# A coupled recurrence with a feed-forward network: the linear terms of an RK4 step regrouped on GpSimd, the square on ScalarE

## The edit

The linear terms of a step are expanded into fixed multiples of p, r0 (clipped), r1, r2 and r3. GpSimd computes them in nine operations per step, six of them 64 to 128 elements wide, and four with a broadcast operand, where it did sixteen of 32 elements before. ScalarE makes the square (one ACTIVATE per stage) instead of VectorE, and drops the p_drive, p_decay and most p_part copies. VectorE loses the squares and the two r_acc operations; in every stage its order is now t_low, base, t_low, cubic. GpSimd's hid_lo goes from slots 5 and 6 (counted from 0, ahead of the stage's operations) to slots 4 and 6 (behind them). p_factors, r0_factors and r1_factors are constants, set once.

```diff
@@ -54,10 +54,37 @@
 
 AQ = [A[3], A[0], A[1], A[2]]
 
-BASE = [float(np.float32(AQ[0] / a)) for a in A[:3]]
-
-BASE_EXCESS = BASE[0] + 2 * BASE[1] + 2 * BASE[2] - 1
-assert float(np.float32(BASE_EXCESS)) == BASE_EXCESS
+def f32(v):
+    return float(np.float32(v))
+
+
+E = [a * EPSILON for a in A[:3]]
+Z = [a * EPSILON * BETA for a in A[:3]]
+
+
+KEEP = [1 - Z[0]]
+KEEP += [1 - Z[1] * KEEP[0]]
+KEEP += [1 - Z[2] * KEEP[1]]
+
+
+CUBIC = [f32(AQ[0] + AQ[0] / A[0]), AQ[1], AQ[2], f32(AQ[3] + 2)]
+R0_TO_1 = f32(AQ[0] / A[1] - E[0] * AQ[0])
+R0_TO_2 = f32(AQ[0] / A[2] + Z[1] * E[0] * AQ[0])
+R1_TO_2 = -E[1] * AQ[1]
+R1_TO_3 = f32(1 + Z[2] * E[1] * AQ[1])
+R2_TO_3 = f32(2 - E[2] * AQ[2])
+
+
+R0_TO_3 = 1 - Z[2] * Z[1] * E[0] * AQ[0] - (
+    (R1_TO_3 - Z[2] * E[1] * AQ[1]) * (CUBIC[0] - AQ[0])
+    + (R2_TO_3 + E[2] * AQ[2]) * (R0_TO_1 + E[0] * AQ[0])
+    + (CUBIC[3] - AQ[3]) * (R0_TO_2 - Z[1] * E[0] * AQ[0]))
+assert abs(f32(R0_TO_3) - R0_TO_3) < 1e-9
+
+
+P_FACTORS = [-KEEP[0], -KEEP[1], -KEEP[2], 1 + P_SELF]
+R0_FACTORS = [R0_TO_2, R0_TO_3, P_FROM[0] * AQ[0]]
+R1_FACTORS = [R1_TO_3, P_FROM[1] * AQ[1]]
 
...
@@ -345,28 +373,22 @@
                     act.activation(half(t_full[:, :], x), half(r[:, i, :], x), ACT.Tanh,
                                    scale=AQ[i] / S).then_inc(tfull_ready[i][x], 1)
 
-                c = A[i] * EPSILON
                 src = r[:, i, :]
                 if i == 0:
                     act.wait_ge(rclip_ready, now)
                     src = r_clip[:, :]
-                if i < 3:
-                    act.activation(p_drive[:, i, :], src, ACT.Copy,
-                                   scale=c * AQ[i]).then_inc(pdrive_ready[i], 1)
-                    if i:
-                        act.wait_ge(pnext_ready[i], now)
-                    else:
-                        act.wait_ge(p_ready, now)
-                    act.activation(p_decay[:, i, :], p[:, i, :], ACT.Copy,
-                                   scale=c * BETA).then_inc(pdecay_ready[i], 1)
-                act.activation(p_part[:, i, :], src, ACT.Copy,
-                               scale=P_FROM[i] * AQ[i]).then_inc(ppart_ready[i], 1)
-                if i == 0:
-                    act.activation(p_part[:, 4, :], p[:, 0, :], ACT.Copy,
-                                   scale=P_SELF).then_inc(pself_ready, 1)
+                act.activation(q_sq[:, i, :], src, ACT.Square,
+                               scale=(AQ[i] / 3) ** 0.5 * AQ[i] / S).then_inc(sq_ready[i], 1)
                 if i == 1:
-                    act.wait_ge(push_ready[0], now)
+                    act.wait_ge(rest_ready, now)
+                    act.wait_ge(base_ready[0], now)
                     q_high(now, at)
+                if i == 2:
+                    act.activation(p_from[:, 0, :], src, ACT.Copy,
+                                   scale=P_FROM[2] * AQ[2]).then_inc(pfrom2_ready, 1)
+                if i == 3:
+                    act.activation(p_from[:, 1, :], src, ACT.Copy,
+                                   scale=P_FROM[3] * AQ[3]).then_inc(pfrom3_ready, 1)
 
             def ffn(c, j, n, s, had, gate, down):
                 if down and s == 3:
@@ -639,6 +661,7 @@
                               ALU.mult).then_inc(scales_step, 1)
 
             dve.wait_ge(cond_in, 16)
+            dve.wait_ge(drive_set, KT)
             dve.wait_ge(scales_step, 6)
             for x in range(2):
                 dve.tensor_scalar(half(r[:, 0, :], x), half(q_cond[:, :], x), S / AQ[0], None,
@@ -671,66 +694,44 @@
                                          scalar=AQ[0] / S, in1=q_parts[:, bass.ds(at, SW)],
                                          op0=ALU.mult, op1=ALU.subtract).then_inc(qlo_ready, 1)
 
-            def stage(s, now, at, first):
+            def stage(s, now, at, u_at, first):
                 i = s % 4
                 src = r_clip[:, :] if i == 0 else r[:, i, :]
 
-                def square():
+                def cubic():
+
+                    dve.wait_ge(sq_ready[i], now)
+                    dve.scalar_tensor_tensor(out=f_slot, in0=q_sq[:, i, :], scalar=CUBIC[i], in1=src,
+                                             op0=ALU.subtract, op1=ALU.mult,
+                                             reverse0=True).then_inc(fq_ready[i], 1)
+
+                def base():
 
                     if i:
                         dve.wait_ge(r_ready[i][1], now)
+                    if i == 0:
+                        dve.wait_ge(p_ready, now)
+                        in0, scale, in1 = p[:, :], -1.0, track[:, bass.ds(u_at, SW)]
+                    elif i == 1:
+                        dve.wait_ge(rest_ready, now)
+                        in0, scale, in1 = r_clip[:, :], R0_TO_1, p_terms[:, 0, :]
+                    elif i == 2:
+                        dve.wait_ge(r0rest_ready, now)
+                        in0, scale, in1 = r[:, 1, :], R1_TO_2, r0_rest[:, 0, :]
                     else:
-                        dve.wait_ge(rclip_ready, now)
-                    dve.scalar_tensor_tensor(out=q_sq[:, i, :], in0=src,
-                                             scalar=-AQ[i] * (AQ[i] / S) ** 2 / 3, in1=src, op0=ALU.mult,
-                                             op1=ALU.mult).then_inc(sq_ready[i], 1)
-
-                def cubic():
-                    dve.wait_ge(sq_ready[i], now)
-                    dve.scalar_tensor_tensor(out=f_slot, in0=q_sq[:, i, :], scalar=AQ[i],
-                                             in1=src, op0=ALU.add, op1=ALU.mult).then_inc(fq_ready[i], 1)
-
-                def rest():
-
-                    if i < 3:
-                        dve.wait_ge(push_ready[i], now)
-                        in0, scale, in1 = r_clip[:, :], BASE[i], push[:, i, :]
-                    else:
-
-                        dve.wait_ge(accpush_ready, now)
-                        in0, scale, in1 = r[:, 3, :], 2.0, acc_push[:, :]
+                        dve.wait_ge(r1rest_ready, now)
+                        in0, scale, in1 = r[:, 2, :], R2_TO_3, r1_rest[:, 0, :]
                     dve.scalar_tensor_tensor(out=base_slot, in0=in0, scalar=scale, in1=in1,
-                                             op0=ALU.mult, op1=ALU.add).then_inc(bpush_ready[i], 1)
-
+                                             op0=ALU.mult, op1=ALU.add).then_inc(base_ready[i], 1)
 
                 if i == 0:
                     clip(now, first)
-                    t_low(i, 0, now)
-                    square()
-                    t_low(i, 1, now)
-                    rest()
-                    cubic()
-                elif i < 3:
-                    square()
-                    t_low(i, 0, now)
-                    rest()
-                    t_low(i, 1, now)
-                    cubic()
-                    if i == 2:
-                        dve.scalar_tensor_tensor(out=r_acc[:, 0, :], in0=r_clip[:, :],
-                                                 scalar=-BASE_EXCESS, in1=r[:, 1, :], op0=ALU.mult,
-                                                 op1=ALU.add).then_inc(acc1_ready, 1)
-                        q_low(now, at)
-                else:
-                    dve.wait_ge(acc1_ready, now)
-                    dve.scalar_tensor_tensor(out=r_acc[:, 1, :], in0=r[:, 2, :], scalar=2.0,
-                                             in1=r_acc[:, 0, :], op0=ALU.mult,
-                                             op1=ALU.add).then_inc(acc2_ready, 1)
-                    square()
-                    t_low(i, 0, now)
-                    cubic()
-                    t_low(i, 1, now)
-                    rest()
+                t_low(i, 0, now)
+                base()
+                t_low(i, 1, now)
+                cubic()
+                if i == 2:
+                    q_low(now, at)
 
             def next_r(s, now):
                 i = s % 4
@@ -738,7 +739,7 @@
                     dve.wait_ge(prod_ready[i][x], now)
                     if x == 0:
                         dve.wait_ge(fq_ready[i], now)
-                        dve.wait_ge(bpush_ready[i], now)
+                        dve.wait_ge(base_ready[i], now)
                     dve.tensor_reduce(half(r[:, (i + 1) % 4, :], x), terms[x], AX.X,
                                       ALU.add).then_inc(r_ready[(i + 1) % 4][x], 1)
 
@@ -790,7 +791,7 @@
                     if recur:
                         if s_ == 4:
                             now = after
-                        stage(s_, now, at if s_ % 4 == 2 else None, first and s_ == 0)
+                        stage(s_, now, at if s_ % 4 == 2 else None, now * SW, first and s_ == 0)
                     if had and s_ == 2:
                         had_at = (c - 1) % 2 * (KT * ROWS)
                         if not isinstance(c, int):
@@ -827,8 +828,12 @@
         @block.gpsimd
         def _(pool):
             pool.wait_ge(cond_in, 16)
-            pool.tensor_scalar(p[:, 0, :], q_cond[:, :], S, -S * P_SHIFT, ALU.mult,
```

(115 more changed lines are left out.)

## The program it belongs to

```python
DT, EPSILON, ALPHA, BETA, CLAMP = 0.01, 0.08, 0.7, 0.8, 20.0
def _derivative(q, p, drive, coupling, bias):
    i_couple = jnp.tanh(q) @ coupling.T
    dq = q - q ** 3 / 3.0 - p + drive + i_couple + bias
    dp = EPSILON * (q + ALPHA - BETA * p)
    return (dq, dp)

def _rk4_step(q, p, drive, coupling, bias):
    dq1, dp1 = _derivative(q, p, drive, coupling, bias)
    dq2, dp2 = _derivative(q + 0.5 * DT * dq1, p + 0.5 * DT * dp1, drive, coupling, bias)
    dq3, dp3 = _derivative(q + 0.5 * DT * dq2, p + 0.5 * DT * dp2, drive, coupling, bias)
    dq4, dp4 = _derivative(q + DT * dq3, p + DT * dp3, drive, coupling, bias)
    q_next = q + DT / 6.0 * (dq1 + 2 * dq2 + 2 * dq3 + dq4)
    p_next = p + DT / 6.0 * (dp1 + 2 * dp2 + 2 * dp3 + dp4)
    return jnp.clip(q_next, -CLAMP, CLAMP), jnp.clip(p_next, -CLAMP, CLAMP)

# scan over 256 steps, x as drive, cond_2048 as first q and p; then on every q of the scan:
x = fwht(x * SU_ug) / SCALE
x_up = x @ W_up.T * (Wscale_ug[:INTER] * SCALE)
x_gate = x @ W_gate.T * (Wscale_ug[INTER:] * SCALE)
x = jax.nn.silu(x_gate) * x_up
x = fwht(x * SU_dp) / SCALE
x = x @ W_down.T * (Wscale_dp * SCALE)      # added to the input x
```

## Where the time went without the edit

| | before |
|---|---|
| median of 3 runs | 1756.24 us (1755.06 to 1756.41) |
| the profiled execution's own time | 1753.28 us |
| its span | 1751.5 us |
| PE busy | 1554.6 us, 89% |
| DVE (VectorE) busy | 1486.0 us, 85% |
| ACT (ScalarE) busy | 1047.1 us, 60% |
| POOL (GpSimd) busy | 1136.1 us, 65% |
| chain that ended last | PE 70%, DVE 10%, ACT 1% |

### Its profile

How to read it: one execution, slowest core, us unless ns; L and a number is a source line. 1 busy time by engine, 2 the same in 40 slices (tenths; PEclk the granted TensorE clock), 3 DMA queues, 4 the chain that set the end, 5 groups by cost and what they waited for, 6 DMA issues and landing times.

```text
span 1751.5 us, 98239 instructions
## 1 busy us (share of the span) xinstructions
PE 1554.6 (89%) x36904; PEld 1241.8 (71%) x36904; DVE 1486.0 (85%) x8572; ACT 1047.1 (60%) x7466; POOL 1136.1 (65%) x4361
## 2 busy tenths in 40 slices
PE   0046777899999999999999999999999999999998
PEld 0016666777777777777777777777777777777776
DVE  6988888788888889898889898889888888888831
ACT  2206666566666666666666666666666666666631
POOL 0636666577767777677767777677767776777721
PEclk9995555699999999999999999999999999999999
DMA  8200000000000000000000000000000000000000
GB/s 315 108 0 4 4 4 4 4 4 4 4 4 28 4 4 4 4 28 4 4 4 28 4 4 4 28 4 4 4 4 28 4 4 4 28 4 4 4 26 13
DMA packets 9199, 32.66 MB, mean 19 GB/s; under 512 B 657, under 2 KB 913, under 8 KB 7570
## 3 DMA queue, kind: packets, MB, share of 16 engines
q1 hardware_dynamic: 8722, 26.39, 4.0%
HBM read 22.20 MB, written 4.19 MB: 15 GB/s over the span
## 4 chain that ended last, share of the span: by engine, by line
PE 70%; DVE 10%; issue 1%; ACT 1%; DVEq 0%
PE rec L437 43%; PE ps_gate L512 9%; PE ps_y L533 8%; PE ps_up L512 8%; DVE r L742 3%; DVE t_parts L650 3%; DVE q_sq L684 1%; PE ps_had L478 1%; DVE rec L702 1%; PE ps_up L478 1%; ACT t_parts L342 0%; ACT xh_hi L389 0%; DVE hid L768 0%; DVE y_sb L777 0%; DVE rec L690 0%
## 5 line engine op out<-in xcount | busy, mean ns | idle before, releaser
L342 ACT ACTIVATE t_parts<-r 128x16 f16<-128x16 f32 x2048 | 425.0, 208 | 576.9 <-DVE r L742 512.1
L437 PEld LDWEIGHTS rec<-t_parts,c_lo 128*128 128x128 f16 x16384 | 496.7, 97 | 295.3 <-ACT t_parts L342 269.2
L437 PE MATMUL rec<-t_parts,c_hi 128*128 128x32 f16 x16384 | 647.0, 179 | 13.0 <-DVE t_parts L650 1.4
L437 PE MATMUL rec<-t_parts,c_lo 128*128 128x32 f16 x16384 | 586.4, 179 | 76.2 <-ACT t_parts L342 72.4
L437 PEld LDWEIGHTS rec<-t_parts,c_hi 128*128 128x128 f16 x16384 | 532.3, 97 | 49.4 <-DVE t_parts L650 22.7
L742 DVE TENSOR_REDUCE r<-rec 128x16 f32<-128x64 f32 x2048 | 425.6, 222 | 130.9 <-PE rec L437 92.6
L650 DVE TENSOR_TENSOR t_parts<-t_full,t_parts 128x16 f16<-128x16 f32 x2048 | 439.8, 215 | 1.1 <-ACT t_full L345 0.2
L345 ACT ACTIVATE t_full<-r 128x16 f32<-128x16 f32 x2048 | 407.9, 199 | 0.0
L861 POOL TENSOR_TENSOR p_move<-p_drive,p_decay 128x32 f32<-128x32 f32 x768 | 203.2, 265 | 264.0 <-ACT p_decay L360 263.8
L864 POOL TENSOR_TENSOR push<-push,p_move 128x32 f32<-128x32 f32 x768 | 195.2, 254 | 60.2
L533 PE MATMUL ps_y<-wd_buf,hid_hi 128*128 128x512 f16 x512 | 171.0, 378 | 1.0 <-ACT hid_hi L375 1.0
(11 more groups left out here) (101 smaller groups left out, 2468.3 us busy)
## 6 DMA issues: line engine op xcount, KB each, us to landing
track<-in_w_up SPq DMA_DIRECT2D x1, 4096.0 KB, 15.1
wd_buf<-in_w_gate SPq DMA_DIRECT2D x1, 4096.0 KB, 23.0
raw<-in_w_down SPq DMA_DIRECT2D x1, 4096.0 KB, 27.5
track<-in_x_state SPq DMA_DIRECT2D x1, 4096.0 KB, 12.2
x_res<-in_x_rows SPq DMA_DIRECT2D x8, 512.0 KB, 3.6
out_rows<-y_sb SPq DMA_DIRECT2D x8, 512.0 KB, 2.9
raw<-in_coupling SPq DMA_DIRECT2D x1, 1024.0 KB, 5.5
h<-in_hadamard SPq DMA_DIRECT2D x1, 64.0 KB, 14.8
```

The lines of the kernel that those rows point to most:

```text
L342: act.activation(t_parts[:, i % 2, 2 * x:2 * x + 2, 0, :], half(r[:, i, :], x).rearrange("p (k b) -> p k b", b=B), ACT.Tanh, scale=AQ[i] / ...
L437: done = pe.matmul(wide[h][:, 0:copies, 0:moving, o:o + B], w[:, kt, a * P:(a + 1) * P], src.broadcast_to((P, copies, moving, B)), start=( ...
```

## Timing with the edit

Change in run time: +2.1%.

| | before | after |
|---|---|---|
| median | 1755.65 us (1754.80 to 1756.41, 4 runs) | 1793.09 us (1792.65 to 1794.38, 4 runs) |
| ratio after to before | | 1.0214, 95% interval 1.0199 to 1.0228 |
| span of the profiled execution | 1751.5 us | 1790.9 us |
| VectorE busy | 1486.0 us | 1353.6 us |
| ScalarE busy | 1047.1 us | 892.9 us |

What follows compares the result with a forecast made beforehand. The bound was each stage's closed loop of reduction, tanh and matmuls. Gains of 0.7 us per body less 0.4 charged for wide GpSimd operations gave net 0.25 over 128 bodies, about 30 us less: 1727 us, range 1695 to 1765.

Steps and rivals of the forecast that it cites:

- TensorE, the tanh and the reduction form a loop: Each RK4 stage: reduction, tanh, c_lo and c_hi matmuls, next reduction; VectorE work counts only where it delays t_low or the reduction.
- three squares a step: On VectorE: the change takes three squares and two accumulations a step off it.
- The gains: Relieved VectorE slots and shifted hid_lo, together with the eighth slot: about 0.7 us per body.
- 0.27 in the sixth slot for hid_lo: Sixth slot: one GpSimd hid_lo subtraction shifts out of it, gaining 0.27 us.
- the third was put at 0.08 us: Third slot: its reduction starts some 0.08 us earlier.
- the fourth at 0.18: Fourth slot: freed by moving t_low ahead of the cubic, about 0.18 us of 0.74.
- the seventh at 0.12: Seventh slot: the other hid_lo goes behind its t_low, 0.12 us by estimate.
- the eighth at the 0.05 that is left: Eighth slot: counted into the 0.7 us per body without a figure of its own.
- The charge for the wide operations: GpSimd beside t_low: 0.1 us in first and fifth slots, 0.05 to 0.1 in second and sixth, 0.4 us per body.
- the hold of one operation: A 96-wide GpSimd operation should hold VectorE for up to 0.17 us, by the hid_lo rows.
- The way to the other side: Wide GpSimd operations hit second t_low in three of four stages: 1.0 us per body lost, 1795 us; slower: chance 0.17.
- neither ScalarE nor GpSimd would become the bound: Whole kernel: ScalarE and GpSimd stay short of full, so neither takes over as the bound.

## Looking back

### Why the prediction was wrong

The prediction was 1727 us (range 1695 to 1765), and the kernel took 1793.1. The main cause of the measured slowdown is that GpSimd's new operations, 64 to 128 elements wide, run beside VectorE's t_low subtractions and base operations and hold them until they end. With their width cut to 32 (which leaves terms out) and all else as in the change, the kernel took 1684.4 us; with the full widths, but begun only after the second t_low of a stage (and hid_lo moved with them), it took 1716.1 us. A single GpSimd addition of each step widened from 32 to 128 elements in the kernel before, beside t_low in two of eight slots, cost 49 us.

The times by slot below are means over 94 bodies, from the first reduction of one slot to that of the next, before and after the change. Point by point:

- That TensorE, the tanh and the reduction form a loop, and that VectorE's work counts only where it delays t_low or the reduction: right. VectorE lost 132 us of busy time, and the kernel got 37 us slower. One count is off: the prediction speaks of three squares a step taken off VectorE, and the change takes four (VectorE has six instructions a step fewer, with the two accumulations). Nothing in its sum hangs on that.
- The gains: the prediction gave the body 0.7 us, of which 0.27 in the sixth slot for hid_lo and 0.43 in the third, fourth, seventh and eighth. Those four gained 62, 122, 146 and 104 ns, which is 0.43 us. The sum is right, and in part by luck: the third was put at 0.08 us and the fourth at 0.18, and both gained less, the seventh at 0.12 and the eighth at the 0.05 that is left, and both gained more.
- The charge for the wide operations: it put 0.1 us each on the first and fifth slots and 0.05 to 0.1 on the second and sixth, and took the top of that, 0.4 us in all. This is the step that failed. The first slot lost 0.17 us, the fifth 0.19, the second 0.27, and the sixth grew by 0.09 even though hid_lo had left it, so 0.36 by the same count: 0.98 us in all. Less the 0.7 gained, a body should then be 0.28 us longer, and the traces give 0.27.
- Why it was too small: the hold of one operation was sized nearly right (0.17 us for a 96-wide one; a t_low of 0.36 us against 0.17 to 0.18 alone is 0.18 to 0.19). But each slot was let to pay for a part of one hold. The operations stand back to back. In the second slot a 64-wide one holds the first t_low for 0.13 us and a 96-wide one the second for 0.19; in the first and fifth the 128-wide multiplication by p takes the first t_low from 175 to about 360 ns in the mean. And in the sixth slot the departure of hid_lo was booked as a gain, while other wide operations took its place: the second t_low took 393 ns there (372 before) and the base operation 336 (212 before). In each of the four slots the extra time of t_low and the base operation (180, 268, 186 and 95 ns) is close to the time that the slot lost (166, 267, 185 and 87).
- The way to the other side that the prediction named, every wide operation on a t_low for its full length and 1795 us, is what happened in kind. That its number lies 2 us from the measured one is in part luck: it counted three stages of a step with 0.17 us each, and the runs show two stages, with 0.17 to 0.36 us each, about 1.0 us per body either way. It got 17%, where the rows of hid_lo, a t_low of 0.40 us beside a GpSimd operation of 0.47, had already shown that such a meeting is paid in full.
- That neither ScalarE nor GpSimd would become the bound: right. Both are 50% busy, and VectorE stood idle ahead of the operations that take GpSimd's results for 0.7 us in the whole run.

The Trainium skill, SBUF — State Buffer, "Who interferes with whom", says that a VectorE instruction with two SBUF inputs contends with a GpSimd instruction that reads SBUF, not with one that only writes it, and that tensor_reduce never does on trn2. The traces agree with the first two: t_low beside an addition or multiplication 96 to 128 elements wide took 0.36 to 0.43 us, and beside a memset added to the kernel before 0.16 us. The reductions kept their 223 ns in the mean (222 before), which fits the third, but they read PSUM here, so no run shows it for a reduction that reads SBUF.

Open: what makes up the 0.9% that the kernel before lost when the square alone went to ScalarE and VectorE's order was changed with it; and how much of the gain to 1716.1 us is owed to the delayed operations and how much to hid_lo, since they were moved together. The first two slots, where neither kernel has a hid_lo, account for 0.27 of the 0.60 us that a body gained.

### What to carry to other kernels

When VectorE and GpSimd share a loop, ask of each GpSimd operation which VectorE operation starts during it, and set the time from its start to its end against that operation's slack; fewer and wider is a gain in busy time and a loss wherever the longer piece meets a VectorE operation with two SBUF inputs on the critical path. "Begin as soon as the input is there" puts both engines at work at the same moment, because they wait for the same tile; start GpSimd when VectorE's urgent operations are done (here 1716 us instead of 1793, with hid_lo moved as well). A relieved engine isn't worth its busy time: look at the slots, not at the shares.

### What the runs showed of the hardware that was not expected

- Added work on GpSimd made the kernel before faster: with a memset of 0.26 us in two of eight slots it took 1722.3 us against 1760.5 (ratio 0.9784). In the sixth slot it moved the hid_lo subtraction, which reads, off a t_low, and that slot alone gave 0.23 of the 0.27 us that a body gained.
- GpSimd's width is cheap for itself and dear for its neighbour: 32, 64, 96 and 128 elements took 251, 320, 384 to 422 and 464 ns in the mean, so 128 elements in one operation cost it under half of four, while the t_low beside it went from 0.17 to as much as 0.43 us.
- A wait on VectorE that belongs to no operation, ahead of t_low, went with a start 0.07 to 0.08 us later: in the kernel with the square alone on ScalarE t_low started 0.42 to 0.45 us after the first tanh in the six slots with such a wait, and 0.35 in the two without. With these waits moved behind t_low, and the cubic moved behind the second t_low in the fourth and eighth slots, the ratio of that kernel to the one before fell from 1.0412 to 1.0089; the two edits weren't run apart.
